# Squares of the fields written over U's rows, in the place of a buffer of features

## The edit

The buffer `feat` and the copies into it are gone. ScalarE squares 96 rows of U in place, half a slab at a time (half 1 first), once the products that read U in that half are there, and TensorE reads the features out of U. The load of the slab that comes four later waits until TensorE is through with the slab. In the start-up, VectorE does slab 0's two subtractions around the copies of v, the number of idle matmuls changes, the corrections of the tables are computed for both halves at once, and the matrix `fold` moves from one input to another.

```diff
@@ sync, fetch
-                if isinstance(s, int) and s == NBUF:
-                    sp.wait_ge(first_feat, 2)
-                else:
-                    sp.wait_ge(feat_ready, s - NBUF)
+                sp.wait_ge(acc_ready, s - NBUF + 1)
                 load(s, n)
@@ scalar
-            def square_fields(s, p, n):
-                wait(act, acc_ready, s - 1)
-                nc.scalar.activation(feat[p][FEATS, :], us[n][FEATS, :], ACT.Square)
-
-            def copy_fields(p, n):
-                nc.scalar.copy(feat[p][quad(3), :], us[n][quad(3), :]).then_inc(feat_ready, 1)
...
+            def square_fields(s, n, half):
+                act.wait_ge(uv_ready, 4 * s + (2 if half == 1 else 4))
+                act.wait_ge(products_ready, 4 * s + (1 if half == 1 else 3))
+                squares = nc.scalar.activation(us[n][FEATS, pair(half)], us[n][FEATS, pair(half)], ACT.Square)
+                if half == 0:
+                    squares.then_inc(feat_ready, 1)
@@ scalar, step
                     square_w(s + 1, q, 0)
...
                         split_high(s + 2, p, after)
-                    square_fields(s + 1, q, m)
-                    if n % 2 == 0:
-                        copy_fields(q, m)
+                    if isinstance(s, int) and s == 1:
+                        square_fields(1, 1, 0)
+                    square_fields(s + 1, m, 1)
                     act.wait_ge(products_ready, 4 * (s + 1) + 2)
                     square_w(s + 1, q, 1)
                     if not isinstance(s, int) or s < SLABS - 2:
                         split_mid(s + 2, p)
-
-                    if n % 2:
-                        copy_fields(q, m)
+                    square_fields(s + 1, m, 0)
@@ scalar, slabs 0 and 1 ahead of the steps
-            square_half(1)
-            copy_half(1)
+            square_fields(0, 0, 1)
             act.wait_ge(xc_in[2], 16)
             split_high(2, 0, 2)
-            square_half(0)
+            square_fields(0, 0, 0)
             act.wait_ge(rot_ready, 2)
             square_w(1, 1, 0)
             split_mid(2, 0)
-            copy_half(0)
             act.wait_ge(products_ready, 6)
             square_w(1, 1, 1)
-            for half in range(2):
-                act.wait_ge(first_in[1][half], 32)
             square_fields(1, 1, 1)
@@ vector, start-up
+            split_low(0)
             dve.wait_ge(vt_ready, 1)
             nc.vector.tensor_copy(vts[:], vt_ps).then_inc(vts_ready, 1)
             dve.wait_ge(v_done, 1)
             nc.vector.tensor_copy(vk[:, 0:WRAP], v_ps).then_inc(v_ready, 1)
+            split_last(0)
...
-            def subtract_fixes(h):
-                dve.wait_ge(fix_ready[h], 2)
+            def subtract_fixes():
+                dve.wait_ge(fix_ready, 2)
                 for n, (t, share) in enumerate(((UV, 1.0), (WW, 0.5))):
-                    nc.vector.scalar_tensor_tensor(w[:, t, columns(h)], w[:, t, columns(h)], share, fixes_ps[h][:, n, :],
-                                                   ALU.mult, ALU.subtract).then_inc(fixed[h], 1)
+                    nc.vector.scalar_tensor_tensor(w[:, t, :], w[:, t, :], share, fixes_ps[:, n, :], ALU.mult,
+                                                   ALU.subtract).then_inc(fixed, 1)
...
-            split_low(0)
-            split_last(0)
@@ tensor
-                        mm = nc.tensor.matmul(acc[p][h][quad(c), :], wf[rows, :], feat[p][rows, chunk(c)], start=opens,
+                        mm = nc.tensor.matmul(acc[p][h][quad(c), :], wf[rows, :], us[n][rows, chunk(c)], start=opens,
...
-            keep_clock_up(acc[1][0], 8)
+            keep_clock_up(acc[1][0], 10)
...
-                    keep_clock_up(acc[1][0], 6)
+                    keep_clock_up(acc[1][0], 3)
...
             mm.then_inc(t_ready, 1)
+            keep_clock_up(acc[0][1], 2)
             pe.wait_ge(picks_ready, 1)
             pe.wait_ge(first_split, 1)
             rotate(0)
...
-            pe.wait_ge(w_ready[0], 1)
+            for h in range(2):
+                pe.wait_ge(w_ready[h], 1)
             pe.wait_ge(fix_in, 16)
-            fixes_of(0)
-            pe.wait_ge(w_ready[1], 1)
-            fixes_of(1)
+            fixes_of_w()
@@ tensor, step
                 pe.wait_ge(xy_ready, s)
-                pe.wait_ge(feat_ready, s + 1)
+                pe.wait_ge(feat_ready, s + 2)
                 contract(s, 1, p, tiles[-1:], UV).then_inc(taken, 1)
-                features(p)
-                features(1 - p, opens=True)
+                features(p, n)
+                features(1 - p, n + 1, opens=True)
```

More of the change, by code:

```diff
@@ L41 @@
 FEATS = slice(0, (Q - 1) * M)
-KZ, KF2, KF1, PICK = slice(0, 4 * M), slice(4 * M, 4 * M + 1), slice(4 * M + 1, 4 * M + 2), slice(4 * M + 2, 8 * M + 2)
+KZ, KF2, KF1, PICK, FOLD = (slice(*ends) for ends in (
+    (0, 4 * M), (4 * M, 4 * M + 1), (4 * M + 1, 4 * M + 2), (4 * M + 2, 8 * M + 2), (8 * M + 2, 9 * M + 2)))
 def index(pair, q, i):
@@ L72, in selections, with small @@
     return (np.tile(pick.reshape(M, P), (CHUNKS, 1)),
-            np.concatenate([fix.reshape(P, 4 * P), fold.reshape(P, M)], axis=1))
-def small(kf, pick):
-    kz = np.zeros((P, KZ.stop + 2 + P), np.float32)
+            fix.reshape(P, 4 * P), fold.reshape(P, M))
+def small(kf, pick, fold):
+    kz = np.zeros((P, FOLD.stop), np.float32)
     kz[0:H2, M] = kz[H2:, M + 1] = kf[M + H1:, 0]
@@ L84, in small @@
     kz[:, PICK] = pick
+    kz[:, FOLD] = fold
     return kz
@@ L110, in cin_kernel @@
         low = [sb(f"low_{p}", [P, CHUNK]) for p in range(2)]
-        feat = [sb(f"feat_{p}", [P, SLAB]) for p in range(2)]
         prod = [sb(f"prod_{p}", [P, TILES, SLAB]) for p in range(2)]
@@ L119, in cin_kernel @@
         k2s = vs[NBUF - 1][:, 0:M * G]
-        kzs = sb("kzs", [P, PICK.stop])
+        kzs = sb("kzs", [P, FOLD.stop])
         tt = prod[1][:, UW:, :].rearrange("p t n -> p (t n)")[:, 0:(M + WRAP) * 2 * M]
@@ L132, in cin_kernel @@
         picks = sb("picks", [P, P], BF16)
-        fixs = sb("fixs", [P, 4 * P + M])
+        fixs = sb("fixs", [P, 4 * P])
         ones = sb("ones", [P, CHUNKS])
@@ L143, in cin_kernel @@
         sum_ps = acc[1][1][:, P:2 * P].rearrange("p (t g) -> p t g", g=G)
-        fixes_ps = [acc[1][h][:, 0:2 * G].rearrange("p (n g) -> p n g", g=G) for h in range(2)]
+        fixes_ps = acc[1][0][:, P:P + 4 * G].rearrange("p (n g) -> p n g", g=2 * G)
         fold_ps = [acc[1][0][0:M, 2 * G:3 * G], acc[1][1][2 * M:3 * M, 2 * G:3 * G]]
@@ L159, in cin_kernel @@
         w_ready = [sem(f"w_ready{h}") for h in range(2)]
-        fix_ready = [sem(f"fix_ready{h}") for h in range(2)]
-        fixed = [sem(f"fixed{h}") for h in range(2)]
+        fix_ready, fixed = sem("fix_ready"), sem("fixed")
         fold_ready = [sem(f"fold_ready{h}") for h in range(2)]
@@ L173, in cin_kernel @@
         feat_ready = sem("feat_ready")
-        first_feat = sem("first_feat")
         taken = sem("taken")
@@ L348, in step @@
                 take_x1(s - 1, q)
-                if isinstance(s, int) and s == 1:
-                    copy_fields(1, 1)
                 if not isinstance(s, int) or s + 1 < SLABS:
@@ L354, in step @@
                     square_w(s + 1, q, 0)
-                    m, turn = (n + 1) % NBUF, it + (n + 1) // NBUF
-                    wait(act, uv_in[m], 32 * turn + (32 if m > 1 else 0))
+                    m = (n + 1) % NBUF
                     if not isinstance(s, int) or s < SLABS - 2:
@@ L451, in _ @@
             nc.vector.tensor_copy(picks[:], kzs[:, PICK]).then_inc(picks_ready, 1)
[L452 to L455, removed]
             def split_low(s):
@@ L464, in split_last @@
                                         ).then_inc(first_split, 1)
-            def columns(h):
-                return slice(h * G, (h + 1) * G)
-            def subtract_fixes(h):
-                dve.wait_ge(fix_ready[h], 2)
+            split_low(0)
+            dve.wait_ge(vt_ready, 1)
+            nc.vector.tensor_copy(vts[:], vt_ps).then_inc(vts_ready, 1)
+            dve.wait_ge(v_done, 1)
+            nc.vector.tensor_copy(vk[:, 0:WRAP], v_ps).then_inc(v_ready, 1)
+            split_last(0)
+            def subtract_fixes():
+                dve.wait_ge(fix_ready, 2)
                 for n, (t, share) in enumerate(((UV, 1.0), (WW, 0.5))):
-                    nc.vector.scalar_tensor_tensor(w[:, t, columns(h)], w[:, t, columns(h)], share, fixes_ps[h][:, n, :],
-                                                   ALU.mult, ALU.subtract).then_inc(fixed[h], 1)
+                    nc.vector.scalar_tensor_tensor(w[:, t, :], w[:, t, :], share, fixes_ps[:, n, :], ALU.mult,
+                                                   ALU.subtract).then_inc(fixed, 1)
             def multiply_w(s, p, n, halves=(1, 0)):
@@ L503, in _ @@
             multiply_w(0, 0, 0, (1,))
-            subtract_fixes(0)
-            subtract_fixes(1)
+            subtract_fixes()
             multiply_w(0, 0, 0, (0,))
```

(26 more changed lines are left out.)

## The program it belongs to

```python
def _cin_layer(x0, x, kernel):                 # B, M, D = 2048, 32, 32
    W = kernel.reshape(m, h_prev, kernel.shape[1])
    return jnp.einsum('bmd,bhd,mho->bod', x0, x, W)
x = x0
for k in (k1, k2, k3):
    x = _cin_layer(x0, x, k)
    finals.append(jnp.sum(x, axis=-1))
logit = jnp.concatenate(finals, axis=-1) @ kf
```

## The kernel as it stood

| | |
|---|---|
| time, median of 3 runs | 306.99 us (306.89 to 308.93) |
| time of the profiled execution | 305.19 us |
| its span | 303.4 us |
| PE busy | 294.4 us (97%) |
| ACT busy | 241.9 us (80%) |
| POOL busy | 228.9 us (75%) |
| DVE busy | 195.7 us (65%) |
| granted TensorE clock, mean | 0.994 |

### One profiled run, no edit

The page is one execution under the profiler, slowest core; times in us unless marked ns, Lnnn a source line. Parts: engine busy times, 40 slices in busy tenths (PEclk is TensorE's granted clock), DMA queues, the critical chain, the costliest instruction groups (busy, mean ns, idle before and its releaser), DMA issues.

```text
span 303.4 us, 7943 instructions
## 1 busy us (share of the span) xinstructions
PE 294.4 (97%) x3196; PEld 87.0 (29%) x3196; DVE 195.7 (65%) x213; ACT 241.9 (80%) x232; POOL 228.9 (75%) x132
## 2 busy tenths in 40 slices
PE   7789989999999999999999999999999999999996
PEld 2452222222222222222222222232222222222221
DVE  1646766666677666667776666677766666777632
ACT  1567997979889797979979797988979798897921
POOL 7558696878797786878788687879878787878800
PEclk9979999999999999999999999999999999999999
DMA  7999999594867848495785939587684949500000
GB/s 255 385 417 423 412 417 419 215 328 177 339 282 286 336 173 349 144 361 218 311 311 220 360 137 351 185 320 294 271 342 157 348 146 354 214 0 2 2 0 3
DMA packets 15415, 77.86 MB, mean 257 GB/s; under 512 B 1832, under 2 KB 2088, under 8 KB 7720
## 3 DMA queue, kind: packets, MB, share of 16 engines
q1 hardware_dynamic: 15256, 77.51, 65.7%
q10 hardware_dynamic: 144, 0.13, 0.3%
HBM read 77.63 MB, written 0.01 MB: 256 GB/s over the span
## 4 chain that ended last, share of the span: by engine, by line
PE 91%; ACT 3%; DMA 2%; POOL 2%; issue 1%; DVE 1%; DVEq 0%
PE acc L560 71%; PE acc L568 9%; PE rot L546 8%; DMA u<-k3p 2%; ACT prod L282 1%; PE acc L616 1%; POOL prod L387 1%; PE acc L592 1%; ACT feat L290 1%; PE acc L579 1%; ACT prod L197 1%; PE acc L626 0%; POOL low L393 0%; POOL split L397 0%; PE acc L639 0%
## 5 line engine op out<-in xcount | busy, mean ns | idle before, releaser
L560 PE MATMUL acc<-prod,w 128*32 128x512 f32 x2048 | 228.4, 597 | 0.0
L387 POOL TENSOR_TENSOR prod<-u,v 128x1024 f32<-128x1024 f32 x64 | 152.9, 2390 | 12.9 <-PE acc L560 11.1
L560 PEld LDWEIGHTS acc<-prod,w 128*32 128x32 f32 x2048 | 64.0, 110 | 147.0 <-issue 133.3
L282 ACT ACTIVATE prod<-rot 128x1024 f32<-128x1024 f32 x64 | 65.4, 1021 | 23.8 <-PE rot L546 23.4
L484 DVE TENSOR_TENSOR prod<-rot,u 128x1024 f32<-128x1024 f32 x64 | 77.7, 1214 | 3.7 <-PE rot L546 3.7
L491 DVE SCALAR_TENSOR_TENSOR xy<-acc,kzs,xsb 128x512 f32<-128x512 f32 x32 | 24.0, 751 | 86.3 <-ACT xsb L311 80.5
L484 DVE TENSOR_TENSOR prod<-rot,v 128x1024 f32<-128x1024 f32 x64 | 77.6, 1213 | 0.0
L290 ACT COPY feat<-u 32x2048 f32<-32x2048 f32 x31 | 58.9, 1899 | 0.6
L397 POOL TENSOR_TENSOR split<-low,split 128x512 bf16<-128x512 f32 x31 | 36.1, 1166 | 30.5 <-ACT split L306 30.5
L286 ACT ACTIVATE feat<-u 96x2048 f32<-96x2048 f32 x31 | 58.8, 1898 | 0.0
L393 POOL TENSOR_TENSOR low<-xc,split 128x512 f32<-128x512 f32 x31 | 36.3, 1170 | 11.9 <-ACT split L302 11.8
(11 more groups left out here) (44 smaller groups left out, 30.8 us busy)
## 6 DMA issues: line engine op xcount, KB each, us to landing
u<-u_rows SPq DMA_DIRECT2D x30, 1024.0 KB, 4.9
v<-v_rows SPq DMA_DIRECT2D x30, 1024.0 KB, 6.9
xc<-x_chunks SPq DMA_DIRECT2D x32, 256.0 KB, 6.9
u<-u_rows SPq DMA_DIRECT2D x4, 512.0 KB, 10.3
v<-v_rows SPq DMA_DIRECT2D x4, 512.0 KB, 11.9
u<-k3p SPq DMA_DIRECT2D x2, 512.0 KB, 5.1
v<-k2t SPq DMA_DIRECT2D x1, 512.0 KB, 6.5
fixs<-fixes SPq DMA_DIRECT2D x1, 272.0 KB, 8.3
```

The costliest lines, as they stand in the source:

```text
L282: nc.scalar.activation(prod[p][:, WW, pair(n)], rot[:, pair(n)], ACT.Square).then_inc(squares_ready, 1)
L387: nc.gpsimd.tensor_tensor(prod[p][:, UV, pair(half)], us[n][:, pair(half)], vs[n][:, pair(half)], ALU.mult).then_inc(uv_ready, 2)
L560: mm = nc.tensor.matmul(acc[p][h][quad(c), :], w[:, t, h * G:(h + 1) * G], prod[p][:, t, chunk(c)], start=(t == first), stop=(first is Non ...
```

## Measured

New time over old: 1.0219, so slower.

The changed kernel takes 313.12 us (median of 10 runs, 312.35 to 314.43) against 306.78 us before (10 runs, 304.74 to 309.54). The ratio is 1.0219, with a 95% interval of 1.0185 to 1.0253: slower by 2.2%. Each ratio here is formed from the fast runs of both kernels and can differ by some tenths of a per cent from the quotient of the two medians beside it. The forecast was 311.4 us in a range of 306.0 to 315.0.

The account below looks back on a forecast made before the run. The prediction took TensorE as the bound from 40 us on. From 307.0 us it added 5.3 for even-step stalls and took off 0.9 in the start-up, giving 311.4 us, range 306.0 to 315.0.

Parts of the forecast that it names:

- TensorE is the bound, and less work for ScalarE gives nothing by itself: From 40 us on TensorE shows no idle time; cutting ScalarE's 3.8 us per slab to two 1.05 us squares alone gains nothing.
- The chain can't slide ahead: the stall comes back at every even step from slab 2 to 30, 15 times: Main loop: TensorE's odd-step end releases GpSimd's start, so TensorE's wait for the square recurs, about +5.3 us in all.
- 0.26 us plus the handoffs, say 0.35: Even step, TensorE's last tile: square of half 0 ends at 150.96, TensorE asks at 150.70; stall about 0.35 us.
- The start-up gives back 0.9 us: Start-up: TensorE's 0.90 us wait at 39.33 for GpSimd's split goes, as ScalarE has less work: -0.9 us.
- 307.0 + 5.3 - 0.9 = 311.4: Whole kernel: starting time plus even-step stalls minus start-up gain, in us; slower by 1.4%.
- Held loads cost nothing: Loads held until TensorE has read U start a slab later, still more than a slab ahead of use: 0.
- The half clock in the start-up stays: Start-up: the 2.08 us hole at 14.26, with the clock at half after it (0.57), was expected to stay.
- nothing stalls, 306.0 us: Last tile's wait comes later or GpSimd ends 0.3 us earlier, leaving only the start-up's gain; no separate chance given.

## Review

### Why the prediction was right, and where it was too small

The change made the kernel slower by 2.2% (313.12 us against 306.78), and the main cause is a new stall of TensorE in 14 of the 15 even steps. The square that overwrites half 0 of U can't start before GpSimd's second product of U and V, GpSimd can't start that work before TensorE is through with the odd slab, and TensorE's wait for the square stood ahead of its last tile of products (a tile is one product table against the slab's four chunks, eight tiles to a slab). Each of these steps got 0.58 us longer (9.64 to 10.22 us). Where GpSimd had nothing to do between its two products, in the last even step, nothing stalled (7.76 us from the step's start to the features, as before). With nothing changed but the place of that wait, behind the last tile, the kernel took 304.86 us (ratio to the kernel before 0.9936, 0.9892 to 0.9981); one tile earlier it took 326.41 us (ratio 1.0628); with GpSimd doing both products first and ScalarE squaring before the middle part of the split, 305.67 us (ratio 0.9996, 0.9956 to 1.0036).

- **"TensorE is the bound, and less work for ScalarE gives nothing by itself": right.** ScalarE's busy time fell from 241.9 to 187.1 us; with the stall taken away in the two ways just told the ratio to the kernel before was 0.9936 and 0.9996, and with the wait behind the last tile the trace takes 253.29 us from slab 3's rotation to slab 31's first matmul of products, exactly what it took before the change.
- **"The chain can't slide ahead: the stall comes back at every even step from slab 2 to 30, 15 times": right but for the last.** In the kernel after, the idle time of the last tile is put down to the square, and GpSimd goes on waiting 0.76 us for TensorE at the start of the chain. The step of slab 30 has no low part of a split between GpSimd's two products; its square ends 6.21 us after the step's start and not 7.29, and TensorE doesn't wait. So there were 14 stalls, and 14 x 0.57 is the 8.04 us by which the steps grew.
- **The size of one stall, "0.26 us plus the handoffs, say 0.35": too small; this is the term that was mis-sized.** It was 0.58. The forecast had the square's end 7.21 us after the step's start; it came at 7.29. The larger part is TensorE's turn at the last tile. The forecast took the printed length of the row of eight tiles, 7.07 us, times 7/8, and came to 6.95 us after the step's start (which was at 143.75). The kernel before shows the last tile by itself, and the features behind it:

```profile
150.54 1.04 PE L560 MATMUL acc<-prod,w 128*32 128x512 f32 x8
151.51 0.66 PE L568 MATMUL acc<-feat,wf 64*32 64x512 f32 x8
```

  TensorE's turn was at +6.79, 0.16 us earlier than reckoned. In the kernel after, whose step starts at 146.73, the same stretch reads:

```profile
153.09 0.61 PE L536 MATMUL acc<-prod,w 128*32 128x512 f32 x4
154.07 1.07 PE L536 MATMUL acc<-prod,w 128*32 128x512 f32 x8 [0.37 <-ACT u L285]
155.07 0.64 PE L544 MATMUL acc<-u,wf 64*32 64x512 f32 x5
```

  The matmuls of products start four at a time every 0.43 us, twice per tile. Behind the four at 153.09 the last tile would have started at 153.52, +6.79; it started at 154.07, +7.34. That is a stall of 0.55 us, and from its start to the features it took 1.00 us where it had taken 0.97: 0.58 in all. The idle time printed, 0.37, is less than the stall, as each row of matmuls is printed 0.6 us long while the next four follow after 0.43. The Trainium skill ("Perfetto Trace Analysis", "Summary: the profiler window per engine type") says that a TensorE row begins at the prefetch and that its end is estimated. The trace agrees: a row of 7.07 us is followed by the next after 7.00.
- **"The start-up gives back 0.9 us": right for the wait, not for the whole start-up.** TensorE's wait of 0.90 us for slab 3's split is gone: from slab 2's rotation to slab 3's it is 8.78 us instead of 9.74. It stays with the start-up's part alone (0.87 us) and is gone in every trace with the squares in place. But slab 2's rotation came 0.44 us later than before (30.03 against 29.59), so that slab 3's started only 0.52 us earlier. The start-up's part by itself moved nothing that can be told (305.21 us, ratio 0.9975, 0.9926 to 1.0024), as forecast.
- **The sum, "307.0 + 5.3 - 0.9 = 311.4": nearer than its terms.** In the two traces the steps grew by 8.04 us, the start-up gave back 0.52, and the span grew by 7.5 us, where the sum had 4.4. That 311.4 is only 1.7 us from the 313.12 measured is in part luck: the 307.0 it starts from lies 1.8 us above the time of the traced execution (305.19), and one stall too many was counted.
- **"Held loads cost nothing": right.** Alone, they gave 305.85 us (ratio 0.9997, 0.9952 to 1.0041), and in that trace no engine waits for a load from 40 us on.
- **"The half clock in the start-up stays": right.** In the kernel after, TensorE stands idle for 1.83 us ahead of 16.66 us (2.08 us before), and the granted clock is at its lower level, half speed, from 20.4 to 22.2 us:

```profile
20.40:22.20 1.80, 1.80 (x18) 0.76 (x17) 1.15 (x3) 0.00 (x0) 1.80 (x1) 0.50 1.07 421
```

- **The other side, "nothing stalls, 306.0 us"**, didn't come, but it is about what the kernel does once the wait stands one tile later (304.86 us) or GpSimd's product ends earlier (305.67 us).

What stays open: what makes slab 2's rotation come later in the start-up, and whether the 0.6% of the kernel with the wait behind the last tile is real. Its trace shows slab 3's rotation 0.65 us earlier (38.68 against 39.33), a span 0.7 us shorter and nothing gained in the steps; that is 0.2%, and single executions differ by more.

### What to carry to other kernels

Writing a result over its input saves a buffer and a copy, but turns "the input is there" into "every reader of the input is done"; add up the last reader's chain from the point where the bounding engine releases it, and compare it with the moment at which that engine asks. Here 55 us less ScalarE work bought nothing against 0.58 us at one wait in 14 steps.

Reckon the moment at which the bounding engine asks from the starts of its instructions, not from the printed length of a row that stands for many of them: here the two differ by 0.16 us, and the stall itself was forecast at 0.26.

When such a wait just misses, look for the engine's own work that can go ahead of it, or for work on the chain that can go behind it (here a low part of 1.17 us), before giving the idea up.

Move a wait by whole packs of matmuls: where four matmuls fill the array's four column groups together, a wait ahead of the last of them is a wait ahead of nearly all of them.

### What the runs showed of the hardware

- **Four matmuls of 128x32 weights on four column groups take as long as one.** In the flow four chunks start every 0.43 us, twice per tile. With three chunks of the last tile let ahead and the fourth held, the fourth still took 0.97 us to the features, against 1.00 for all four, and the time of the kernel stayed (313.55 us with the wait ahead of the fourth chunk, 313.12 us with it ahead of all four, each about 2.2% over the kernel before). The Trainium skill ("TensorEngine Tiling (Array Packing)", "Key Properties") says that "Different tiles can execute LdWeights and Matmul in parallel"; the trace agrees, with weight loads four at a time every 0.43 us.
- **The idle time printed ahead of a matmul is less than the stall.** It is 0.37 us where the tile started 0.55 us late, since the matmuls ahead of it are printed 0.6 us long at a pace of four every 0.43 us. The restart itself cost little: 1.00 us from the last tile's start to the features, against 0.97 without a stall.
- **The same start-up stands longer at the half clock in some executions.** Three traces of kernels with one and the same start-up have the full granted clock again from 23 us on, with a mean of 0.79 from 18 to 26 us, and reach slab 1's products at 30.66 to 30.87 us. Two others have 0.69 from 23 to 24 us and 0.58 from 24 to 25 us, a mean of 0.65 and 0.57, and reach them at 31.66 and 32.24.
- **An activation that writes over its own input is no slower**: 1.058 us in place for 96x1024 values, 1.05 us into another buffer.
